# Two attention layers with sparse feed-forward parts on one core: half of a causal term cut to the last 64 keys of its block

## The chip, the cores and the metric

The kernel runs on one core of a Trainium2 chip. The metric is the time of one execution on the device in microseconds (us). It was run three times before the change: median 749.93 us, lowest 748.12, highest 750.44. Engines: PE is TensorE (its weight loads are shown apart, as PEld), DVE is VectorE, ACT is ScalarE, POOL is GpSimd, SP only issues DMAs. PE writes into banks of PSUM (PB[n], 128 partitions of 512 fp32 columns).

## The reference, cut to what matters

Two layers, each with attention and a sparse feed-forward part, on 4 sequences of 256 tokens with 256 features. In both layers attention has 16 heads of 16 features and 4 groups of keys and values, and a query sees only keys up to its own position:

```python
scores = jnp.einsum('bhqd,bhkd->bhqk', q, k) * (1.0 / np.sqrt(d))
causal = jnp.triu(jnp.ones((s, s), dtype=bool), k=1)
scores = jnp.where(causal[None, None, :, :], -jnp.inf, scores)
attn = jax.nn.softmax(scores, axis=-1)
out = jnp.einsum('bhqk,bhkd->bhqd', attn, v)
```

The feed-forward parts (routed experts in layer 0, low-rank adapted experts in layer 1) are not touched.

## The kernel before, in words

Everything stays on one core, and the order of the work on each engine is written out by hand, with semaphores between the engines. Attention takes the stages at 26 to 107 us (layer 0) and 411 to 492 us (layer 1); the same code, `attention(l)`, runs in both.

The softmax needs the largest score of each query ahead of the exponentials, so the scores are computed twice: first with the queries on the partitions ("scores for the maximum": `scores_late` and `scores_early`, banks 4 to 7), then with the keys on the partitions and the negated maximum added (`scores_all_queries`, `scores_late_queries`, banks 0 and 1). One unit of work is a pair of banks, one for each **slot**: slot 0 has its operands on partitions 0 to 63 (`rows_of[0]`), slot 1 on partitions 64 to 127. Two matmuls with 64 rows, one for each slot, can lie in the two halves of the array.

- `scores_late(st)`: queries 128 to 255 of a sequence against all 256 keys, two heads in each slot. L1384 makes the scores. Then L1388 adds a causal term on keys 128 to 255, where the diagonal lies.
- `scores_early(n)`: queries 0 to 127 against keys 0 to 127, four heads in each slot. L1403 makes the scores, L1407 adds the causal term.

The causal term is a matmul, too: a 128 x 128 mask (0, or -1e30 for keys later than the query) as a product with an identity. Since a slot has only 64 rows, the mask takes two matmuls into the same bank, c = 0 and c = 1, each with 64 queries. The tiles are `rotated` (128 partitions x 2 x 128, bf16; the stationary operand, an identity and one rotated by 64) and `causal` (the mask rows of the same queries, moving operand, repeated over the heads with a broadcast). In partition r of half c, `rotated` chooses one query, and `causal` holds its mask over the 128 keys. On partitions 0 to 63 (slot 0), c = 0 is for queries 0 to 63 of the block and c = 1 for queries 64 to 127; on partitions 64 to 127 (slot 1) it is the other way round. The second of each slot, c = 1, raises the semaphore `a_mm0` or `a_mm1`.

DVE waits for these semaphores, slot 0 first, and takes the maxima out of the banks with one reduction per slot (`maxima`, L857) into `MX`; that raises `max`, and `max_taken` on PE waits for it two units later, ahead of writing the bank again. When all maxima of a sequence are there, `transposed_max(b)` turns them on PE (L1416), ACT negates them (L577), DVE makes their low part (L875), and `scores_all_queries` (L1436, L1439) of the next sequence waits for that. ACT takes the exponentials from the banks of the second scores (L597), POOL puts zeros above the diagonal (L406, L416), and PE multiplies with the values (`values`, L1476, L1479) and turns the result to tokens (`values_to_tokens`, L1488).

The order on PE in the steady part, for n in 0 to 7 (two groups each): all queries (2n), late scores for the maximum (2n + 5), some replication of keys and queries over the partitions (`replicate`, L1354, L1355), values (2n - 1), late queries (n), early scores for the maximum (n + 2), values to tokens, all queries (2n + 1), `transposed_max` in every second n, late scores for the maximum (2n + 6), values (2n). At the start of each layer's attention come 5 late and 2 early units with replication and the projections (`qkv`, L1272 to L1274) between them. A layer has 16 late and 8 early units.

Of the kernel before, what the change touches and what calls it, by code (L numbers as in the profile page):

```python
# [78 lines left out]
def two_layers(nc, x, wqkv0, bqkv0, wqkv1, bqkv1, wo, bo, wr, w0, we, a13, w1, out):  # L79
# [5 lines left out]
    def sem(name):  # L85
        if name not in sems:
            sems[name] = ctx.enter_context(nc.semaphore(name))
        return sems[name]

    def sb(name, shape, dt=F32):  # L90
        return ctx.enter_context(nc.sbuf_tensor(name, shape, dt))

    with ctx:
# [5 lines left out]
        rotated = sb("rotated", [128, 2, 128], BF16)  # L99
# [4 lines left out]
        causal = sb("causal", [128, 2, 128], BF16)  # L104
# [24 lines left out]
        slot = sb("slot", [128, K0 * NT], U32)  # L129
# [116 lines left out]
        def tsl(t):  # L246
            return slice(t * 128, (t + 1) * 128)
# [1019 lines left out]
        def _(pe):  # L1267
            mm = nc.tensor.matmul

            def three(out_, wh, wl, xh, xl, start, stop):  # L1270

                mm(out_, wh, xh, start=start, stop=False)  # L1272
                mm(out_, wl, xh, start=False, stop=False)  # L1273
                return mm(out_, wh, xl, start=False, stop=stop)  # L1274
# [82 lines left out]
            def attention(l):  # L1357
                rows_of = (slice(0, 64), slice(64, 128))

                def built(st):  # L1360
                    pe.wait_ge(sem("rep_act"), len(REP) * l + NREP * (st // (2 * G)) + 3 * (st % G) + 3)

                def banks_for_max(unit):

                    return [PB[A_BANKS[(2 * unit + slot) % 4]] for slot in range(2)]

                def max_taken(unit, slot):
                    if unit >= 2:
                        pe.wait_ge(sem("max"), 48 * l + 2 * unit + slot - 3)

                def scores_late(st):


                    unit, b, g = 3 * (st // 2) + st % 2, st // G, st % G
                    q, banks = b * S + 128, banks_for_max(unit)
                    built(st)
                    if unit % 6 == 1 and unit > 6:

                        pe.wait_ge(sem("nm_lo"), 2 * (4 * l + unit // 6))
                    for j in range(2):  # L1380
                        for slot, r in enumerate(rows_of):
                            if j == 0:
                                max_taken(unit, slot)
                            mm(banks[slot][:, j * S:(j + 1) * S], QS[r, 2 * g + j, q:q + 128], KS[r, g, b * S:(b + 1) * S],  # L1384
                               start=(j == 0), stop=False)
                    for c in range(2):
                        for slot, r in enumerate(rows_of):
                            last = mm(banks[slot][:].rearrange("p (j k) -> p j k", j=2)[:, :, 128:256], rotated[r, c, :],  # L1388
                                      causal[r, c, :].unsqueeze(1).broadcast_to([64, 2, 128]), start=False, stop=(c == 1))
                            if c:  # L1390
                                last.then_inc(sem(f"a_mm{slot}"), 1)

                def scores_early(n):


                    unit, b = 3 * n + 2, n // 2
                    q, banks = b * S, banks_for_max(unit)
                    for i in range(4):
                        g, j = 2 * (n % 2) + i // 2, i % 2
                        for slot, r in enumerate(rows_of):  # L1400
                            if i == 0:
                                max_taken(unit, slot)
                            mm(banks[slot][:, tsl(i)], QS[r, 2 * g + j, q:q + 128], KS[r, g, q:q + 128],  # L1403
                               start=(i == 0), stop=False)
                    for c in range(2):
                        for slot, r in enumerate(rows_of):
                            last = mm(banks[slot][:].rearrange("p (j k) -> p j k", j=4), rotated[r, c, :],  # L1407
                                      causal[r, c, :].unsqueeze(1).broadcast_to([64, 4, 128]), start=False, stop=(c == 1))
                            if c:
                                last.then_inc(sem(f"a_mm{slot}"), 1)  # L1410

# [85 lines left out]
                pe.wait_ge(sem("qkv_lo"), 6 * l + 3)  # L1497
                pe.wait_ge(sem("kvf"), 2 * l + 1)
                scores_late(0)
                replicate(l, range(6, 9))  # L1500
                scores_late(1)
                replicate(l, range(9, 12))
                scores_early(0)
                scores_late(2)
                replicate(l, (12,))
                scores_late(3)
                scores_early(1)
                qkv(l, 1, 0)
                transposed_max(0)
# [4 lines left out]
                for n in range(B * G // 2):  # L1514
                    scores_all_queries(2 * n)
                    if n == 0:
                        pe.wait_ge(sem("qkv_lo"), 6 * l + 6)
                    if 2 * n + 5 < B * G:
                        scores_late(2 * n + 5)
                    replicate(l, REP_IN_STEPS.get((n, "late"), ()))  # L1520
                    if n:
                        values(2 * n - 1)
                    scores_late_queries(n)
                    replicate(l, REP_IN_STEPS.get((n, "masked"), ()))
                    if 2 * n + 5 < B * G:
                        scores_early(n + 2)
                    replicate(l, REP_IN_STEPS.get((n, "early"), ()))
                    if n:
                        values_to_tokens(n - 1)
                    scores_all_queries(2 * n + 1)  # L1530
                    if n % 2 and (n + 1) // 2 < B:
                        transposed_max((n + 1) // 2)
                    if 2 * n + 6 < B * G:
                        scores_late(2 * n + 6)
                    replicate(l, REP_IN_STEPS.get((n, "end"), ()))
                    values(2 * n)
# [299 lines left out]

            pe.wait_ge(sem("ident"), 1)
            attention(0)
            to_features(1, 0)
            router(0, 0)  # L1840
            ffn0()

            routed()
            attention(1)
            for h in range(NC):
                pe.wait_ge(sem("att"), 8 * 1 + 4 * h + 4)
# [3 lines left out]
            for t in range(NT):  # L1850
# [3 lines left out]
                for kt in range(KT):  # L1854
                    last = three(o, XTh[:, kt, tsl(t)], XTl[:, kt, tsl(t)], woh[:, kt, :], wol[:, kt, :],
                                 kt == 0, kt == KT - 1)
# [80 lines left out]
```

## Time and profile before

| | before |
|---|---|
| three runs | 748.12, 749.93, 750.44 us |
| the profiled execution | 749.68 us |
| its span, first to last instruction | 747.8 us |
| PE busy | 661.1 us, 88% |
| DVE busy | 385.7 us, 52% |
| ACT busy | 273.3 us, 37% |
| POOL busy | 229.8 us, 31% |
| mean granted TensorE clock | 0.966 |
| chain that ended last | PE 77%, DVE 14%, ACT 3%, DMA 2% |

Busy time of PE counts each matmul from its start to its modelled end, and overlapping ones once. In the rows of a timeline, a line gives the start in us, the time from the first start to the last end of a merged group, the engine, line, operation, tiles, shape and count, and in brackets the idle time before it with what ended it. "issue" stands for no wait that the profile shows. `64*128 64x256` is a matmul with 64 rows and 128 columns of weights and 256 moving columns. A timeline with a narrow window lists the instructions that touch that window, so a count that grows from one window to the next dates a start.

### The profile page before, as it was taken

How to read it: one execution, taken by the hardware profiler on the slowest of the kernel's cores; microseconds unless marked ns; L12 is line 12 of the kernel's file. 1: busy time of each engine (PE TensorE's matmuls, PEld its weight loads, DVE VectorE, ACT ScalarE, POOL GpSimd, SP SyncE). 2: the span in 40 equal slices, each digit the busy share in tenths (PEclk: the TensorE clock that was granted, in tenths of full speed). 3: DMA queues.
4: the chain of work that ended last, by engine and by line, in shares of the span. 5: the costliest groups of instructions: out<-in, count | busy, mean ns of one | idle time of the engine just before them, and what ended most of it. 6: DMA issues, size and time to landing. Idle time of an engine off the chain costs nothing.

```text
span 747.8 us, 10720 instructions
## 1 busy us (share of the span) xinstructions
PE 661.1 (88%) x3873; PEld 477.8 (64%) x3873; DVE 385.7 (52%) x830; ACT 273.3 (37%) x486; POOL 229.8 (31%) x257
## 2 busy tenths in 40 slices
PE   1999978999989999999946999966699999799994
PEld 1756645778756666666635566654588887588873
DVE  8655853753343333333326655576934446944444
ACT  3556544343311212111123566633443333133331
POOL 7023360167002121212253033422812321823210
PEclk9999999999999999999986999997899999999999
DMA  2600028573222121212131000021011212021200
GB/s 78 215 1 2 2 108 356 206 253 110 110 79 40 32 43 30 43 29 44 15 85 35 2 1 2 2 106 63 1 43 48 79 50 77 1 76 52 71 0 29
DMA packets 20595, 48.95 MB, mean 65 GB/s; under 512 B 2368, under 2 KB 13504, under 8 KB 20544
## 3 DMA queue, kind: packets, MB, share of 16 engines
q1 hardware_dynamic: 16464, 43.11, 16.7%
q0 software_dynamic: 4080, 5.15, 4.1%
q8 instruction: 33, 0.54, 0.3%
q14 instruction: 18, 0.15, 0.1%
HBM read 37.82 MB, written 10.43 MB: 65 GB/s over the span
## 4 chain that ended last, share of the span: by engine, by line
PE 77%; DVE 14%; ACT 3%; DMA 2%; issue 1%; POOL 1%; SPq 0%; DVEq 0%
PE PB L1631 11%; PE PB L1272 11%; PE PB L1274 10%; PE PB L1273 10%; PE PB L1681 7%; PE PB L1720 5%; PE PB L1639 3%; DVE XNP L827 2%; PE PB L1354 2%; PE PB L1476 2%; PE PB L1674 2%; PE PB L1436 2%; PE PB L1355 1%; DVE MX L857 1%; PE PB L1384 1%
## 5 line engine op out<-in xcount | busy, mean ns | idle before, releaser
L377 POOL TENSOR_TENSOR W1L<-W1R,W1H 128x1024 fp32r<-128x1024 f32 (+1 forms) x28 | 52.3, 1871 | 110.1 <-ACT W1H L521 110.1
L1631 PE MATMUL PB<-WE,XGT 128*128 x184 | 84.6, 603 | 0.4 <-issue 0.4
L466 POOL DMA_INDIRECT total<-RY,out_row x23 | 36.0, 1566 | 155.8 <-DVE RY L1132 155.8
L857 DVE TENSOR_REDUCE MX<-PB 128x2 f32<-128x512 f32 (+1 forms) x96 | 60.9, 684 | 40.5 <-PE PB L1407 26.7
L691 ACT ACTIVATE RHT<-PB 128x512 f32<-128x512 f32 x23 | 13.7, 597 | 142.0 <-PE PB L1674 142.0
L597 ACT ACTIVATE P<-PB 128x512 f32<-128x512 f32 x96 | 52.1, 595 | 23.4 <-PE PB L1439 19.1
L1220 DVE TENSOR_TENSOR XM<-SK,PB 128x512 f32<-128x512 f32 x28 | 19.2, 686 | 74.1 <-PE PB L1274 42.1
L1681 PE MATMUL PB<-WE,RHT 128*128 x230 | 55.7, 389 | 0.8 <-ACT RHT L691 0.8
L1631 PEld LDWEIGHTS PB<-WE,XGT 128*128 128x128 f32 x184 | 33.9, 193 | 34.9 <-issue 34.8
L521 ACT ACTIVATE XKh<-XK 128x512 fp32r<-128x512 f32 x42 | 26.4, 632 | 78.0 <-DVE XK L1226 76.8
L1291 PE MATMUL PB<-ident,XNP 128*128 128x128 f32 x80 | 15.9, 366 | 38.9 <-DVE XNP L827 38.9
L406 POOL TENSOR_SCALAR_AFFINE_SELECT P<-P 128x256 f32<-128x256 f32 x64 | 26.2, 411 | 77.5 <-ACT P L597 75.1
L1681 PEld LDWEIGHTS PB<-WE,RHT 128*128 128x128 f32 x230 | 41.8, 190 | 12.5 <-issue 7.7
L1124 DVE COPY RHT<-PB 128x128 f32<-128x128 f32 x23 | 6.7, 292 | 65.1 <-PE PB L1674 65.1
L1291 PEld LDWEIGHTS PB<-ident,XNP 128*128 128x128 f32 x80 | 13.0, 190 | 41.0 <-DVE XNP L827 30.6
L813 DVE TENSOR_TENSOR XKl<-XK,XKh 128x512 fp32r<-128x512 f32 x42 | 29.0, 692 | 12.9 <-ACT XKh L521 12.5
L1272 PE MATMUL PB<-XKh,W1H 128*128 128x512 f32 x84 | 33.1, 394 | 1.6 <-DVE XKl L813 1.6
L377 POOL TENSOR_TENSOR WL<-WR,WH 128x768 fp32r<-128x768 f32 x10 | 18.7, 1870 | 47.4 <-ACT WH L521 47.4
L1274 PE MATMUL PB<-XKl,W1H 128*128 128x512 f32 x84 | 32.8, 390 | 0.0
L1273 PE MATMUL PB<-XKh,W1L 128*128 128x512 f32 x84 | 32.7, 389 | 0.0
L1272 PE MATMUL PB<-XTh,WH 128*128 128x512 f32 x80 | 32.2, 402 | 0.5 <-ACT counts L656 0.5
L1274 PE MATMUL PB<-XTl,WH 128*128 128x512 f32 x80 | 31.6, 395 | 0.0
(273 smaller groups left out, 1621.0 us busy)
## 6 DMA issues: line engine op xcount, KB each, us to landing
WE<-in_we SPq DMA_DIRECT2D x16, 960.0 KB
W1R<-in_w SPq DMA_DIRECT2D x14, 768.0 KB, 4.3
WR<-in_w SPq DMA_DIRECT2D x10, 384.0 KB, 3.5
slots<-empty SPq DMA_DIRECT2D x1, 2990.0 KB, 11.6
XG<-slots SPq DMA_DIRECT2D x23, 130.0 KB, 2.1
X<-in_x SPq DMA_DIRECT2D x4, 256.0 KB, 4.4
total<-X SPq DMA_DIRECT2D x1, 1024.0 KB, 4.7
X<-total SPq DMA_DIRECT2D x4, 256.0 KB, 3.6
```

Of the source, the lines that this page charges most:

```text
L377: g.tensor_tensor(dst, src, f32(hi), ALU.subtract).then_inc(sem(then), 1)
L466: g.indirect_dma_start(out=total0, out_offset=bass.IndirectOffsetOnAxis(ap=out_row[:, i % 4:i % 4 + 1], axis=0), in_=RY[:, i % 2, :], in_o ...
L597: a.activation(dst(slot), src, ACT.Exp, scale=D ** -0.5).then_inc(sem("exp"), 1)
L813: v.tensor_tensor(dst, src, f32(hi), ALU.subtract).then_inc(sem(then), 1)
L857: v.tensor_reduce(out_(slot), bank_view(PB[A_BANKS[(2 * unit + slot) % 4]][:]), axis=AX.X, op=ALU.max)\
L1272: mm(out_, wh, xh, start=start, stop=False)
L1273: mm(out_, wl, xh, start=False, stop=False)
L1274: return mm(out_, wh, xl, start=False, stop=stop)
L1291: last = nc.tensor.transpose(bank(kt)[:, tsl(t)], XN[:, 4 * h + t, tsl(kt)], ident[:])
L1631: last = mm(PB[3 * (j % 2) + n][:], XGT[:, j % 2, kt, :], cols_of(ev, kt * WGU + n * 512, 512), start=kt == 0, stop=kt == KT - 1)
L1681: last = mm(PB[7][:, 128:128 + H], RHT[:, i % 2, k, :], cols_of(before, KT * WGU + k * H, H), start=k == 0, stop=k == IT0 - 1)
L1720: last = mm(PB[w][:], a_, b_[:, w, 1, et, :], start=False, stop=(et == ET - 1 and b_ is MAl), skip_group_check=True)
```

## The change

The two places that add the causal term call a helper, `masked`, in place of the matmul. The helper takes the same operands, but for the half with the later queries (queries 64 to 127 of the block: c = 1 in slot 0, c = 0 in slot 1) it leaves out the first 64 keys, where the mask of these queries is zero throughout. So of the four matmuls of a unit, two keep their columns (256 late, 512 early) and two get half of them (128 and 256). Order, counts, semaphores and the tiles stay.

```diff
+                def masked(bank, slot, i, j, k0):
+
+                    r, first = rows_of[slot], 64 if i != slot else 0
+                    keys = bank[:].rearrange("p (j k) -> p j k", j=j)[:, :, k0 + first:k0 + 128]
+                    return mm(keys, rotated[r, i, :], causal[r, i, first:].unsqueeze(1).broadcast_to([64, j, 128 - first]),
+                              start=False, stop=(i == 1))
+
@@ scores_late @@
                     for c in range(2):
                         for slot, r in enumerate(rows_of):
-                            last = mm(banks[slot][:].rearrange("p (j k) -> p j k", j=2)[:, :, 128:256], rotated[r, c, :],
-                                      causal[r, c, :].unsqueeze(1).broadcast_to([64, 2, 128]), start=False, stop=(c == 1))
+                            last = masked(banks[slot], slot, c, 2, 128)
                             if c:
                                 last.then_inc(sem(f"a_mm{slot}"), 1)
@@ scores_early @@
                     for c in range(2):
                         for slot, r in enumerate(rows_of):
-                            last = mm(banks[slot][:].rearrange("p (j k) -> p j k", j=4), rotated[r, c, :],
-                                      causal[r, c, :].unsqueeze(1).broadcast_to([64, 4, 128]), start=False, stop=(c == 1))
+                            last = masked(banks[slot], slot, c, 4, 0)
                             if c:
                                 last.then_inc(sem(f"a_mm{slot}"), 1)
```

## Rows read from the trace of the kernel before

**Rows 1.** The page, section 1: each engine's busy us, share of the span, instructions.

```profile
PE 661.1 (88%) x3873; PEld 477.8 (64%) x3873; DVE 385.7 (52%) x830; ACT 273.3 (37%) x486; POOL 229.8 (31%) x257
```

**Rows 2.** Windows: us; busy us (count) of PE, PEld, DVE, ACT, POOL; granted clock; DMA.

```profile
26.50:43.00 16.50, 16.22 (x123) 10.50 (x121) 10.37 (x17) 7.17 (x14) 0.00 (x0) 1.00 0.37 117
...
60.00:92.00 32.00, 30.98 (x432) 20.45 (x428) 23.22 (x46) 19.40 (x38) 12.27 (x26) 1.00 0.01 2
...
445.00:477.00 32.00, 30.98 (x432) 20.44 (x428) 21.77 (x42) 19.50 (x38) 12.40 (x26) 1.00 0.01 2
```

**Rows 3.** Lines: durations min/median/max (ns), first and last start, for L1388, L1407, L1384, L1403.

```profile
L1388 PE MATMUL PB<-causal,rotated x128: 269/274/283, 27.4 to 469.8; 64*128 64x256 bf16 x128
...
L1388 PEld LDWEIGHTS PB<-causal,rotated x128: 92/95/98, 27.4 to 469.7; 64*128 64x128 bf16 x128
...
L1407 PE MATMUL PB<-causal,rotated x64: 376/381/391, 32.1 to 472.2; 64*128 64x512 bf16 x64
...
L1384 PE MATMUL PB<-KS,QS x128: 271/278/464, 27.1 to 469.6; 64*128 64x256 f32 x128
...
L1403 PE MATMUL PB<-KS,QS x128: 268/272/326, 31.6 to 471.9; 64*128 64x128 f32 x128
...
L1403 PEld LDWEIGHTS PB<-KS,QS x128: 182/188/188, 31.6 to 471.8; 64*128 64x128 f32 x128
```

**Rows 4.** Timeline, windows ending at 83.00 and at 83.30: an unstaggered late unit, its successor.

```profile
82.89 0.28 PE L1388 MATMUL PB<-causal,rotated 64*128 64x256 bf16 x2
...
82.89 0.39 PE L1388 MATMUL PB<-causal,rotated 64*128 64x256 bf16 x4
...
83.22 0.13 PEld L1476 LDWEIGHTS PB<-P,VAP 128*17 128x17 f32 x8 [0.21 <-issue]
```

**Rows 5.** Timeline, PE, windows 34.6 to 35.2 and 35.6 to 36.1: L1403 behind a wait.

```profile
34.69 0.32 PE L1403 MATMUL PB<-KS,QS 64*128 64x128 f32 x1
...
35.29 0.66 PE L1403 MATMUL PB<-KS,QS 64*128 64x128 f32 x7 [0.27 <-DVE MX L857]
```

**Rows 6.** Timeline, PE: staggered units, and matmuls of 512 and 256 columns together.

```profile
35.68 0.71 PE L1407 MATMUL PB<-causal,rotated 64*128 64x512 bf16 x4
...
61.72 0.56 PE L1436 MATMUL PB<-QS,KS 64*128 64x512 f32 x2
...
62.05 0.28 PE L1439 MATMUL PB<-NM,HOT 64*128 64x256 f32 x1
...
62.53 0.46 PE L1388 MATMUL PB<-causal,rotated 64*128 64x256 bf16 x4
...
78.61 0.45 PE L1388 MATMUL PB<-causal,rotated 64*128 64x256 bf16 x4
```

**Rows 7.** Timeline, 59.0 to 61.9 and 73.7 to 77.9: two batch changes of layer 0.

```profile
59.65 0.38 PEld L1416 LDWEIGHTS PB<-ident,MX 128*32 128x32 f32 x16
...
73.75 0.60 PE L1407 MATMUL PB<-causal,rotated 64*128 64x512 bf16 x4
...
74.28 0.42 PEld L1488 LDWEIGHTS PB<-ident,OTS 128*128 128x128 f32 x4 [0.42 <-issue]
...
74.39 1.29 DVE L857 TENSOR_REDUCE MX<-PB 128x4 f32<-128x512 f32 x2 [1.94 <-PE PB L1407]
...
75.73 0.38 PEld L1416 LDWEIGHTS PB<-ident,MX 128*32 128x32 f32 x16 [0.34 <-DVE MX L857]
...
76.44 0.39 ACT L577 ACTIVATE NM<-PB 128x256 fp32r<-128x256 f32 x1 [2.32 <-PE PB L1416]
...
77.79 0.25 PEld L1436 LDWEIGHTS PB<-QS,KS 64*128 64x128 f32 x2 [0.26 <-DVE NM L875]
```

**Rows 8.** Timeline, start of attention in layer 0: DVE behind the early unit at 32.10.

```profile
32.75 4.28 DVE L857 TENSOR_REDUCE MX<-PB 128x4 f32<-128x512 f32 x7 [1.34 <-PE PB L1407]
```

**Rows 9.** Timeline, 84.7 to 86: the exponentials and the scores that wait for them.

```profile
84.76 1.09 ACT L597 ACTIVATE P<-PB 128x512 f32<-128x512 f32 x2 [0.82 <-PE PB L1439]
...
85.89 0.19 PEld L1454 LDWEIGHTS PB<-QS,KS 64*128 64x128 f32 x2 [0.21 <-ACT P L597]
```

## The prediction

> **What bounds the kernel now.** I read the page first: PE is busy for 88% of the span its weight loads for 64%, and no other engine for more than 52% [rows 1]. The windows of the stages come next. The edited matmuls run only in the two attention stages, and there PE is busy 16.22 of 16.50 us at the start and 30.98 of 32.00 us in the steady part, at a granted clock of 1.00, which is 2.4 GHz [rows 2]. So PE sets the pace of these stages, and removing work from it is the right kind of edit. The question is how much of the removed work lies in the way of the next instruction. That can't be read from busy time. I therefore went on to the view by line, for the durations, and to the timeline in very narrow windows, because the edited matmuls run in pairs: slot 0 on partitions 0 to 63, slot 1 on partitions 64 to 127.
>
> **The change part by part.** No instruction is added or removed. There are 128 matmuls at L1388 and 64 at L1407 over both layers, four to a unit of scores, so 32 late and 16 early units [rows 3]. In each unit the order of issue is slot 0 term 0, slot 1 term 0, slot 0 term 1, slot 1 term 1. After the change the term with the earlier queries keeps its length (F, full) and the one with the later queries has half the columns (H). Slot 0 has the earlier queries in term 0 and slot 1 has them in term 1, so the order becomes F, H, H, F.
>
> The price of a column: L1407 with 512 columns takes 381 ns and L1388 with 256 takes 274 ns, so 256 columns are 107 ns and 128 are 53 ns [rows 3]. A late F shortened to H gives up 53 ns, an early one 107 ns. If every slot's saving shortened the path, it would be 32 x 53 + 16 x 107 ns = 3.4 us. That is the upper bound.
>
> _The pair._ In most units the two slots start together: in a window that ends 0.11 us after the first start there are two matmuls of L1388, and the whole four span 0.39 us, which is one duration of 0.28 plus one step of 0.11 to 0.12 [rows 4]. So the wall cost of a unit is two steps of a full column count, not four. In the new order each pair is one F and one H. The first pair's H ends early, but the slot that it frees has nothing until slot 0's second matmul, ahead of it in the program, has started, and that one waits for slot 0's F. The start of the fourth matmul, an F, then comes at the same moment as now, and so does the end of the unit. What follows on PE uses another shape of the array and starts 0.33 us after the start of the unit, about 0.2 us after the last pair's start [rows 4]: it waits for the last of the four. So an unstaggered unit saves **nothing** on PE.
>
> This rests on starts in program order across the two halves of the array. The trace shows that order where a wait holds a matmul back: at 34.69 us the first L1403 of slot 0 runs alone and the other seven all start from 35.29 us, though only slot 1's next one waits for DVE and slot 0's half is free [rows 5]. It doesn't show it for a half that is merely busy, which is why I keep a rival for it.
>
> The Trainium skill, page "TensorE: Matmul & The Clock Gate", section "Part 3: Packing small matmuls — row/col tiling", has matmuls start and end strictly in program order, even on different row groups; by it the unstaggered unit gains 0, and without it up to 53 or 107 ns.
>
> _The staggered units._ In some units slot 1 runs behind slot 0 by d: the unit at 62.53 us spans 0.46 us instead of 0.39 (d = 0.07), that at 78.61 us 0.45 (0.06), and the early one at 35.68 us 0.71 against 0.60 for an unstaggered one (d = 0.11) [rows 6, 7]. There slot 1 is late by d because its own first matmul is in its way. When that becomes an H, its second catches up with slot 0: it gains the smaller of d and the saving, so 53, 53 and 107 ns. All three are followed by PE work that waits for nothing else. A fourth (34.32 us, late) is followed by the wait on DVE of [rows 5] and counts nothing.
>
> _The earlier signal for slot 0._ Slot 0's second matmul is now an H, and it is the one that tells DVE that the maximum may be taken. In every early unit that signal comes 107 ns sooner, staggered or not. Mostly DVE has time in hand. It matters in three places per layer. Twice, the last early unit of a batch feeds a chain in which each step waits for the one before: DVE idle until L1407, two reductions, PE's L1416, ACT's L577, DVE's L875, PE's L1436 [rows 7]. PE's weight loads stood idle for 0.34 us ahead of L1416, where a plain switch costs 0.21 us [rows 4, 7], so 0.13 us can be won there, more than 0.107. There are two such places per layer (75.73 us and, with 0.33 us, 89.06), and each gives 107 ns. The third is the start of attention: DVE is idle until the early unit at 32.10 us and then works through seven reductions without a pause [rows 8], and PE waits for them at 35.29 us [rows 5]: 107 ns more. At the first batch change (59.65 us) L1416 has no such wait, and I count nothing [rows 7].
>
> _The sum._ Per layer 107 + 107 (start) + 53 + 53 (staggered) + 107 + 107 (batch changes) = 534 ns; the second layer's windows show the same counts and PE time [rows 2], and its units lie in the same pattern, so 1.07 us in all. The profiled execution took 749.68 us (the span of 747.8 us and 1.9 around it, both in the table of times): 748.6. The median of the three runs is 749.93, so the same sum there gives **748.8 us**.
>
> _What is costed at nothing, with bounds._ The access pattern changes from runs of 128 columns to runs of 64. The nearest rows: four runs (L1407) cost the same per column as two (L1388), since 107 ns for 256 columns is full rate [rows 3]; below nothing isn't possible, and above I allow the whole late saving. The same bound comes from the shortest matmul in sight: L1403 with 128 columns takes 272 ns where L1384 with 256 takes 278, so fp32 weights (188 ns a load) hide a shorter stream [rows 3]. If H behaved like that, the late units would give about 5 ns instead of 53 and the sum would be 0.9 us. I take 53, because these weights are bf16, 95 ns a load [rows 3], and load ahead. Nothing moves on any DMA queue, and no wait is added.
>
> Time given back later: the exponentials. At 84.76 us two of them take 1.09 us and end at 85.85, and PE's L1454 starts at 85.89, named as waiting for them [rows 9]. PE and ACT arrive there together, so what PE saves in the unit between them would be lost; no term of my sum lies in such a unit.
>
> **The rivals.**
> _The halves are independent_ (chance 0.17). Slot 1's second F starts as soon as its H ends, and every unit ends 53 or 107 ns sooner. For it: halves that are busy are not shown to block each other. Against it: [rows 5]. Units ahead of a wait for an exponential, a replicated operand or the negated maximum lose it again; over my sum five late and two early units per layer remain, 5 x 53 + 2 x 107 = 479 ns, so 2.0 us in all: 747.9 us. The Trainium skill, page "TensorEngine Tiling (Array Packing)", section "Key Properties", says that tiles operate independently and can load weights and multiply in parallel; by it the time would be this rival's.
>
> _Nothing is left_ (0.12). The signal gains are absorbed by work that DVE or ACT has queued, or H costs what F costs: 749.9 us, at most 0.3 us below.
>
> _A mixed pair doesn't overlap_ (0.05), the one on the slow side. If a half-length matmul beside a full one made them run one after the other, a late unit would cost 107 ns more and an early one 213 ns: 32 x 107 + 16 x 213 = 6.8 us, 756.7 us. It decides as soon as the members of a pair start more than about 0.05 us apart. Against it: two matmuls of 512 columns start at 61.72 us and run for 0.56 us together, and one of 256 columns starts beside them at 62.05 us and takes its usual 0.28 [rows 6].
>
> _The forecast_ has 0.62; the remaining 0.04 are for a shift elsewhere, to either side.
>
> **How the numbers follow.** Likeliest 748.8. The range must reach the independent halves (747.9) and no gain (749.9); the three runs before lie between 748.12 and 750.44, so I widen each end by some 0.7 us: 747.2 to 750.6. About 0.3%, or 2.2 us, is what a measurement of this kernel can tell from no change. The forecast and the empty case lie inside it. Independent halves lie at 2.0 us, near the edge, so half of that rival counts as faster: 0.1 with the rest. Slower is the unoverlapped pair and some of the rest, 0.06. Same: 0.84.
>
> **What the profile after will show.** L1388 in two forms of some 274 and 220 ns, L1407 of 381 and 274. The right mechanism: an unstaggered unit of four still followed by its successor after 0.33 us (late) and 0.53 us (early) [rows 4, 7], the fourth matmul starting 0.12 or 0.23 us after the first. Independent halves: successor after 0.28 and 0.42 us. Signal: the first reduction after an early unit starts about 0.53 us after that unit's start instead of 0.64 [rows 7]. The idle time ahead of L1416 at the batch changes falls from 0.34 to about 0.23 us. A spread of the pair's starts above 0.05 us would prove the slow rival. The forecast fails if attention shortens by clearly more than 0.6 us a layer, or not at all.

## The result, and the profile after

The change made the kernel faster by more than the range allowed: 745.33 us median against 749.57 before (ten runs of each), ratio 0.995, interval 0.9929 to 0.9971. Forecast were 748.8 us in a range of 747.2 to 750.6, and a chance of 0.84 for no difference that can be told from noise. Two more sets of times of the same kernel gave 0.9959 (0.9938 to 0.998) and 0.9956 (0.9932 to 0.998), with medians of 745.87 and 747.85 us; the last of these lies inside the range.

The changed kernel scatters more than the one before. Its ten runs lie between 742.68 and 751.4 us, those of before between 748.12 and 750.49, and the execution that was profiled is the slowest of the ten: 751.4 us, a span of 749.6, a mean granted clock of 0.957. So total against total of the two profiles misleads, and the profile after is read stage by stage. Line numbers below L1360 are as before; the two causal matmuls are now both L1367 (in the helper), and the later lines have moved by some: L1384 is L1391, L1403 is L1409, L1416 is L1421, L1436 is L1441, L1439 is L1444, L1454 is L1459, L1476 is L1481, L1488 is L1493.

First the pair of slots, in the timeline of PE of the changed kernel, with windows that end at 81.07, 81.12 and 81.18 us, and then the successor. It is the unstaggered late unit that answers to [rows 4]:

```profile
81.02 0.28 PE L1367 MATMUL PB<-causal,rotated 64*128 64x256 bf16 x2
...
81.02 0.34 PE L1367 MATMUL PB<-causal,rotated 64*128 64x256 bf16 x3
...
81.02 0.34 PE L1367 MATMUL PB<-causal,rotated 64*128 64x256 bf16 x4
...
81.29 0.13 PEld L1481 LDWEIGHTS PB<-P,VAP 128*17 128x17 f32 x8 [0.16 <-issue]
```

Two start at once, as before. But a third one is there before 81.12 us, at most 0.1 us after the first, and the successor comes 0.27 us after the unit's start and not 0.33. The other unstaggered late units of layer 0 have their successor after 0.26 or 0.27 us, too.

The batch change of layer 0 that answers to [rows 7]:

```profile
72.14 0.50 PE L1367 MATMUL PB<-causal,rotated 64*128 64x512 bf16 x4
...
72.58 0.42 PEld L1493 LDWEIGHTS PB<-ident,OTS 128*128 128x128 f32 x4 [0.32 <-issue]
...
72.68 1.29 DVE L857 TENSOR_REDUCE MX<-PB 128x4 f32<-128x512 f32 x2 [1.89 <-PE PB L1367]
...
74.02 0.38 PEld L1421 LDWEIGHTS PB<-ident,MX 128*32 128x32 f32 x16 [0.33 <-DVE MX L857]
...
76.08 0.25 PEld L1441 LDWEIGHTS PB<-QS,KS 64*128 64x128 f32 x2 [0.31 <-DVE NM L875]
```

The early unit is 0.50 us long instead of 0.60, its successor follows after 0.44 us instead of 0.53, and DVE's first reduction after 0.54 us instead of 0.64, as forecast for the signal. The chain to L1421 is 0.10 us shorter, too (1.88 instead of 1.98 us from the unit's start). PE's idle time ahead of it stays at 0.33: PE itself arrives 0.10 us sooner as well, so the 0.23 us that I forecast there didn't come.

Then the clock. Windows of the tail of the first attention (92 to 100 us) and of the start of the second (425 to 440 us), first of the kernel before, then of the changed one; columns as in [rows 2]:

```profile
92.00:100.00 8.00, 7.00 (x88) 4.41 (x80) 2.25 (x9) 5.22 (x10) 4.94 (x10) 1.00 0.00 0
...
425.00:440.00 15.00, 13.41 (x122) 8.24 (x122) 8.44 (x14) 10.39 (x18) 3.67 (x8) 1.00 0.01 1
```

```profile
92.00:100.00 8.00, 7.02 (x65) 4.03 (x64) 1.49 (x4) 4.42 (x9) 4.07 (x10) 0.79 0.01 2
...
425.00:440.00 15.00, 13.41 (x97) 8.37 (x95) 5.77 (x10) 9.06 (x15) 2.86 (x6) 0.77 0.00 1
```

A granted clock of 0.79 over 8 us is 2 x 0.21 x 8 = 3.4 us at half clock (1.2 GHz), and 0.77 over 15 us is 6.9 us. Before, both windows ran at full clock. PE is as busy in wall time (13.41 us in both second windows) but gets through 97 matmuls there instead of 122, although the second attention had begun 1.25 us sooner. In this execution the change was paid back inside its own stages.

### The profile page after: what moved, and what is told of

It is laid out like the page before. It is cut to its first block, busy times and chain, and to the rows that moved or that the text cites. A ratio compares the mean times of both kernels' runs of the same rounds, so it can differ in the third digit from the quotient of the medians.

```text
span 749.6 us, 10720 instructions
## 1 busy us (share of the span) xinstructions
PE 663.1 (88%) x3873; PEld 480.4 (64%) x3873; DVE 385.6 (51%) x830; ACT 273.8 (37%) x486; POOL 229.7 (31%) x257
## 4 chain that ended last, share of the span: by engine, by line
PE 76%; DVE 14%; ACT 5%; DMA 2%; issue 1%; POOL 1%; SPq 0%; DVEq 0%
PE PB L1636 11%; PE PB L1272 11%; PE PB L1274 10%; PE PB L1273 10%; PE PB L1686 7%; PE PB L1725 5%; PE PB L1644 3%; DVE XNP L827 2%; PE PB L1481 2%; PE PB L1354 2%; PE PB L1679 2%; PE PB L1441 2%; PE PB L1355 1%; DVE MX L857 1%; ACT P L597 1%
## 5 line engine op out<-in xcount | busy, mean ns | idle before, releaser
L857 DVE TENSOR_REDUCE MX<-PB 128x2 f32<-128x512 f32 (+1 forms) x96 | 60.7, 685 | 41.4 <-PE PB L1367 41.3
L1636 PEld LDWEIGHTS PB<-WE,XGT 128*128 128x128 f32 x184 | 34.0, 194 | 34.7 <-issue 34.6
L1273 PE MATMUL PB<-XTh,WL 128*128 128x512 f32 x80 | 31.5, 394 | 0.0
```

Source lines behind the costliest of these rows:

```text
L857: v.tensor_reduce(out_(slot), bank_view(PB[A_BANKS[(2 * unit + slot) % 4]][:]), axis=AX.X, op=ALU.max)\
L1636: last = mm(PB[3 * (j % 2) + n][:], XGT[:, j % 2, kt, :], cols_of(ev, kt * WGU + n * 512, 512), start=kt == 0, stop=kt == KT - 1)
```

## The experiments

Each kernel was timed beside the kernel before, 8 to 12 runs of it against 19 to 35 of before. Besides the ratio I use one length per layer from each profile, from the start of the first of the 24 causal units to the start of the last. For the kernel before and for the paired order (below) the rows of the timeline of PE are:

```profile
27.43 0.39 PE L1388 MATMUL PB<-causal,rotated 64*128 64x256 bf16 x4
...
87.08 0.61 PE L1407 MATMUL PB<-causal,rotated 64*128 64x512 bf16 x4
...
412.04 0.39 PE L1388 MATMUL PB<-causal,rotated 64*128 64x256 bf16 x4
...
471.98 0.61 PE L1407 MATMUL PB<-causal,rotated 64*128 64x512 bf16 x4
```

```profile
27.08 0.34 PE L1367 MATMUL PB<-causal,rotated 64*128 64x256 bf16 x4
...
85.66 0.50 PE L1367 MATMUL PB<-causal,rotated 64*128 64x512 bf16 x4
...
406.39 0.34 PE L1367 MATMUL PB<-causal,rotated 64*128 64x256 bf16 x4
...
465.32 0.50 PE L1367 MATMUL PB<-causal,rotated 64*128 64x512 bf16 x4
```

So 59.65 and 59.94 us before, 58.58 and 58.93 with the new lengths: 1.07 and 1.01 us shorter. The same subtraction for the other kernels of this kind:

```text
kernel                     layer 0  layer 1  ratio (interval)         mean clock
before, again               59.63    59.91   1.0008 (0.9993, 1.0023)   0.966
changed, first profile      58.57    61.91*  0.995  (0.9929, 0.9971)   0.969
changed, second             58.54    60.43*  0.9959 (0.9938, 0.998)    0.970
changed, third              58.56    61.91*  0.9956 (0.9932, 0.998)    0.967
paired order                58.58    58.93   0.9968 (0.9944, 0.9992)   0.969
only slot 0                 59.42    59.72   0.9995 (0.9978, 1.0012)   0.966
only slot 1                 59.40    59.70   1.0009 (0.9991, 1.0028)   0.965
late units only             59.10    59.44   0.9988 (0.9971, 1.0005)   0.967
early units only            59.10    59.42   0.9987 (0.9973, 1.0)      0.968
* with 3.4 us (second) or 6.8 us (first, third) at half clock inside
```

**The changed kernel again**, without an edit, for a second profile:

> The changed kernel once more, for a second profile and for more times with their granted clocks. Theory A (the two halves of the array are served independently): a late unit is followed by its successor 0.27 us after its start and an early one 0.43 us (before: 0.32 and 0.53), the two attention stages together are 2.0 to 2.5 us shorter, and what the total moves beyond that goes with the granted clock: executions with a mean clock near that of before (0.966) lie about 2.4 us below before, those at 0.972 lower by 1 to 3 us more. Theory B (starts in program order across the halves, my forecast): late unit 0.32, early 0.53, both stages together 1.1 us shorter. Theory C (the total of the after kernel is one distribution that has nothing to do with the clock): times don't follow the granted clock. The total: A 744 to 748, B 748.5.

Units are as in the first profile (successor after 0.27 and 0.43 us), so theory B falls. The first layer is 1.1 us shorter, like in the paired order. The second is 60.43 us with 3.4 us at half clock inside, and 61.91 with 6.8 in the other two profiles: (60.43 - 58.93) / 3.4 = 0.44 us lost per us at half clock. So the second layer of the changed kernel was never profiled at full clock; its own gain there is taken from the paired order. The twelve times follow the clock, from 742.89 us (0.974) to 750.79 (0.962), so theory C falls as well.

**The paired order.** Slot 1 takes its terms the other way round:

```diff
-                            last = masked(banks[slot], slot, c, 2, 128)
+                            last = masked(banks[slot], slot, c ^ slot, 2, 128)
```

The same is done in the early units, and the flag `stop` moves to the term that is now last.

> Slot 1 takes its two terms the other way round, so the order of issue is full, full, half, half instead of full, half, half, full; all columns are those of the changed kernel. Theory A (halves independent): each slot still streams one full and one half, the unit ends at the same time, so the attention stages and the time equal those of the changed kernel within 0.3%, late unit 0.27, early 0.43 us. Theory B (program order): the matched pairs save 53 and 107 ns in every unit, which the mixed order can't, so this kernel would be 2 us faster than the changed one if the changed one saved only 1.1 us.

The same lengths, and a late unit again 0.34 us long with its successor 0.27 us after its start. Whether the two full terms meet or not makes no difference that shows; the sum of each slot is the same in both orders. That is theory A.

**Only slot 0, only slot 1.** The condition in the helper becomes one slot:

```diff
-                    r, first = rows_of[slot], 64 if i != slot else 0
+                    r, first = rows_of[slot], 64 if (slot, i) == (0, 1) else 0
```

and `(1, 0)` for the other.

> Only slot 0 has the shortened term; slot 1 streams two full ones as before. Theory A: no unit ends earlier on PE (successor after 0.32 and 0.53 us), what is left is the earlier signal of slot 0: 3 places per layer x 107 ns = 0.6 us in all, 0.1%. Theory B gives the same 0.6 us here. If PE's saving were counted by total columns and not by the longer slot, half of the gain of the attention stages (1.2 us) would be seen and the successor would come at 0.30 and 0.48 us.

> Only slot 1 has the shortened term, slot 0 streams two full ones. Theory A: slot 0 ends last in unstaggered units, so nothing there; in the staggered ones slot 1 is late and gains 53, 53 and 107 ns per layer: 0.4 us in all. Theory B: the same 0.4 us. If total columns counted, 1.2 us.

With slot 0 alone the first late unit keeps 0.39 us and its successor's distance (0.32). What is left is 0.23 and 0.22 us a layer. Slot 1 alone gives 0.25 and 0.24 us. That is 0.45 us for both layers in the one case and 0.49 in the other. Expected were 0.6 and 0.4, but a third of the 0.6, the place behind the last early unit, lies outside this length, so 0.43 each is what to compare with. The two don't add up to the changed kernel: 0.5 us a layer apart, 1.1 together. A unit lasts as long as its longer half, and only when both halves are shorter does it end sooner. Neither total differs from before by more than its interval.

The case with slot 1 alone also shows which matmul starts early. Its first late unit, windows ending at 26.11, 26.15 and 26.25 us:

```profile
26.07 0.28 PE L1367 MATMUL PB<-causal,rotated 64*128 64x256 bf16 x2
...
26.07 0.34 PE L1367 MATMUL PB<-causal,rotated 64*128 64x256 bf16 x3
...
26.07 0.39 PE L1367 MATMUL PB<-causal,rotated 64*128 64x256 bf16 x4
```

The third to start is there before 26.15 us, at most 0.08 us after the first. Slot 0's first has 256 columns, and before, one such step took 0.11 to 0.12 us, so it can't be slot 0's second, which is the third in the program. It is slot 1's second, the fourth in the program, which has overtaken it. The unit still takes 0.39 us, because slot 0 has two full terms.

**Late units only, early units only.** The condition gets `and j == 2` or `and j == 4`.

> Only the late units (L1388 of before) have the short term, the early ones stream full terms. Theory A: 32 units, each with its successor 0.27 us after its start instead of 0.32, some of it lost ahead of waits: both attention stages together 1.0 to 1.4 us shorter, successor of an early unit still at 0.53 us. Theory B: 0.2 us (only staggered units). If the clock's share comes with the time saved, the total is 1.3 to 2 us below before.

> Only the early units (L1407 of before) have the short term. Theory A: 16 units of 107 ns, 1.7 us at most, some of it lost ahead of waits: both attention stages 1.0 to 1.5 us shorter; late unit still 0.32 us. Theory B: 0.9 us (signal at three places a layer plus one staggered unit). If both parts add up, e6 and e7 together give the 2.4 us of the changed kernel.

Late units give 0.55 and 0.50 us, early ones 0.55 and 0.52, each inside what theory A expected for the attention stages (1.0 to 1.4 and 1.0 to 1.5 us). The sums, 1.10 and 1.02, are those of the changed kernel in layer 0 (1.08 to 1.11) and of the paired order in layer 1 (1.01). In the totals neither part is clear of noise: both intervals of the ratio reach 1.0 or past it.

**Before again, and the changed kernel with the time given back.** The second has five needless matmuls per layer in a place where PE is on the path:

```diff
+                if h == 1 and i == 0:
+                    for _ in range(5):
+                        mm(PB[QKV_BANKS[h][i]][:], wqh[:, 0, tsl(m)], XTh[:, 0, cols(h)], start=True, stop=True)
```

> The kernel before under a label of its own, for a second profile of it. Theory A (independent halves, plus a granted clock that follows where the idle stretches fall): ratio 1.000, mean clock 0.965, and half-clock stretches in places other than in the first profile (one near 110 us or none, none inside attention between 425 and 440 us). Theory D (the extra gain of the changed kernel beyond 2.4 us is chance in the sampling of the clock): mean clock of this label as often 0.969 as 0.965.

> The changed kernel with five needless matmuls of 512 columns (0.23 us each, 1.17 us) per layer ahead of the second half's projections, in a bank that the real ones then overwrite. PE is on the path there, so the attention stages are about as long as before (2.35 us given back). Theory A with a clock that follows the timing of what comes after attention: mean clock falls back to 0.965 and the time to that of before, 749 to 750 us. Theory E (the clock gain comes from the smaller number of columns in attention itself): the mean clock stays at 0.969 and the time is 748 us.

Before again is no different from before. With the fillers the changed kernel's two lengths are 59.69 and 60.08 us, so the attention time is given back in full. The ratio is 0.9995 (0.998 to 1.001) and the mean clock 0.966: both are back at the values of before, as theory A has it. Only the clock speaks against E (0.969): its 748 us lies inside the interval, with 748.63 before in this set. The added matmuls are columns as well, so this doesn't separate the time from the columns.

**No causal term at all in the scores for the maximum.** L1367 is left out of both kinds of units, and the last score matmul raises the semaphore. The maximum may then be that of a key the query can't see. The softmax stays what it is as long as nothing underflows, and the zeros above the diagonal come from POOL as before.

```diff
-                    for c in range(2):
-                        for slot, r in enumerate(rows_of):
-                            last = masked(banks[slot], slot, c, 2, 128)
-                            if c:
-                                last.then_inc(sem(f"a_mm{slot}"), 1)
+                            if j:
+                                last.then_inc(sem(f"a_mm{slot}"), 1)
```

> The scores for the maximum get no causal term at all: L1388 and L1407 of before are gone, the last score matmul of each slot raises the semaphore, and the maximum is taken over keys that the query may not see, too. A softmax is the same for any number taken off as its maximum, as long as the exponentials don't underflow, so nothing of the result changes but rounding. Theory A (PE is the bound and the exponentials are next): by PE alone 16 x 0.24 + 8 x 0.45 = 7.4 us per layer relative to before; but the loop scores, exponentials, next scores takes 1.9 us for each pair of banks whatever PE saves, and that is where late units already stand, so mostly the early units' steps shorten: 3 to 4 us per layer, total 741 to 744 us. Theory F (PE alone is the bound, the exponentials follow): 14 us or more less than before, 735 us.

Ratio 0.9961 (0.9939 to 0.9982): no better than the change, with all 192 causal matmuls gone. The median of 746.12 us misses both theories (741 to 744, and 735). Its mean clock is 0.956, the lowest of all. In layer 0, in the order before and then this kernel, from the first reduction to the last transposed maximum:

```profile
27.85 0.69 DVE L857 TENSOR_REDUCE MX<-PB 128x2 f32<-128x512 f32 x1 [2.08 <-PE PB L1388]
...
89.07 0.32 PE L1416 MATMUL PB<-ident,MX 128*32 128x128 f32 x4
```

```profile
27.10 0.69 DVE L857 TENSOR_REDUCE MX<-PB 128x2 f32<-128x512 f32 x1 [1.83 <-PE PB L1391]
...
85.38 0.65 PE L1415 MATMUL PB<-ident,MX 128*32 128x128 f32 x16
```

61.22 against 58.28 us, 2.9 us less, although a half-clock stretch lies inside. That is just below the 3 to 4 us expected for a layer. The windows of this kernel show that stretch and those of the second layer:

```profile
24.00:44.00 20.00, 18.57 (x108) 12.63 (x108) 12.62 (x21) 10.48 (x21) 1.04 (x3) 0.91 0.41 128
411.00:426.00 15.00, 13.57 (x84) 8.78 (x82) 10.77 (x19) 6.51 (x11) 0.15 (x1) 0.89 0.00 1
425.00:440.00 15.00, 14.21 (x106) 9.10 (x104) 5.91 (x10) 9.63 (x19) 3.67 (x8) 0.77 0.00 1
```

There is half clock in three places of attention where the profiles of the kernel before have none. In the second layer, where they add up to some 10 us, the time from the start of the first reduction for the maximum to that of the last is 60.9 us against 60.7 before: nothing is left of the gain in this execution.

**The changed kernel a third time:**

> The changed kernel a third time, beside a run of the kernel before on this chip. Theory A with a clock that follows the timing: attention again 1.2 us shorter per layer where no half-clock stretch falls into it, mean clock near 0.969, and the time higher by more than 0.3 us for each us spent at half clock; executions differ mainly in whether a half-clock stretch falls into the start of the second attention (before: none there) or its end. Theory D (chance): mean clock at 0.965 and the ratio at 0.9968 (2.4 us).

The ratio is again 0.9956; the mean clock is 0.967, between the two expectations, and D's ratio of 0.9968 lies in the interval (0.9932 to 0.998), so this run doesn't decide between them.

**Matmuls that nobody reads, put where PE waits anyway** (512 columns each; three after the first scores for the exponentials, three ahead of the thirteenth, one ahead of each pair of banks in the last steps), once in the changed kernel and once in the one without causal terms:

```diff
+                def idle_work(bank, k):
+                    for _ in range(k):
+                        mm(PB[bank][:], rotated[:, 0, :], causal[:, 0, :].unsqueeze(1).broadcast_to([128, 4, 128]),
+                           start=True, stop=True)
```

> The changed kernel, with matmuls of 512 columns whose result nobody reads put on PE only where it waits for another engine anyway: three after the first scores for the exponentials of a layer (PE waits 0.9 us there), three ahead of the thirteenth (0.8 us), and one ahead of each pair of banks in the last steps, where PE waits about 0.4 us for an exponential. Theory A with a clock that follows what PE does (G): no half-clock stretch falls into attention any more (in the three profiles of the changed kernel one of 3.4 us at 94.5 us in two, and 3.4 or 6.8 us at 427 to 436 us in all), executions above 748 us become rare, the median falls to 743 to 744 us, ratio 0.992. Against it (H): the clock in attention doesn't depend on these idle places, the ratio stays at 0.9955 or rises by the matmuls' own time, at most 0.2%.

> The kernel without any causal term in the scores for the maximum, with the same idle-time matmuls. At full clock its attention was some 4 us a layer shorter than before in the first layer's profile (the changed kernel 1.1 to 1.2), but its mean granted clock was 0.956. G: part of the clock comes back and the median falls below 744 us. H: it stays at 746 us, since its half-clock stretches also fall to 34 and 417 us, where none of the added matmuls is near.

In the profile of the changed kernel with idle-time work both attention windows stand at full clock:

```profile
88.00:100.00 12.00, 10.96 (x116) 6.72 (x117) 5.01 (x16) 7.30 (x15) 6.99 (x14) 1.00 0.01 1
...
425.00:440.00 15.00, 14.10 (x138) 8.52 (x136) 7.08 (x12) 11.65 (x21) 4.68 (x10) 1.00 0.01 2
```

Its twelve times lie between 744.09 and 748.4 us. None is above 749 us, but only 5 of 34 are in the changed kernel, so in twelve that can be chance; above 748 us are two of twelve, against 7 of 34. The ratio of 0.9963 (0.9948 to 0.9977) and the median of 747.06 us are what H expects and not G's 743 to 744. The other kernel has 0.9949 (0.993 to 0.9969) and a clock of 0.959; its median of 745.97 us is H's 746, too. Neither beats the changed kernel beyond its interval. In the profile of that other kernel the time from the first to the last reduction is 57.6 and 58.0 us in the two layers, against 60.4 and 60.7 before: with less half clock in the second layer than without the idle work, the missing causal terms give 2.7 us there.

## Why the prediction was wrong, point by point

**The step that failed** is the pair: "The first pair's H ends early, but the slot that it frees has nothing until slot 0's second matmul, ahead of it in the program, has started", and so "an unstaggered unit saves **nothing** on PE". The halves are served independently. With slot 1 alone, slot 1's second matmul starts at most 0.08 us after the unit's start, past one that is ahead of it in the program; in the changed kernel a third matmul is there after at most 0.1 us, and late and early units end 0.05 and 0.10 us sooner. What I had taken for evidence was a matmul held back by a semaphore [rows 5]. That wait held back all seven matmuls behind it, of both slots; a busy half held back only its own. I had written that the trace doesn't show the second case and gave it 0.17, too little for a case without a row against it. The Trainium skill has both sides: the page "TensorEngine Tiling (Array Packing)", section "Key Properties", is borne out by these runs. The strict program order of the page "TensorE: Matmul & The Clock Gate", section "Part 3: Packing small matmuls — row/col tiling", is not, for halves with unequal columns; there the measurement decides.

**The size of that rival** held: 0.534 + 0.479 = 1.01 us per layer. The last 107 ns of this sum lie behind the last unit's start, which leaves 0.91 for the length in the table; measured were 1.07 and 1.01 in the paired order and 1.08 to 1.11 in layer 0 of the changed kernel. From the first unit to L1416 behind the last one, where the whole sum applies, layer 0 is 61.63 us before and 60.46 in the paired order, 1.17 less. One item of it was wrong without harm. I let units ahead of an exponential lose their gain. They keep some: from the unit at 67.28 us to the next, with a wait for an exponential between, it is 1.84 us, and 1.90 before (68.82 to 70.72 us). The next unit is then staggered (0.40 us long instead of 0.34):

```profile
67.28 0.34 PE L1367 MATMUL PB<-causal,rotated 64*128 64x256 bf16 x4
...
68.32 0.54 PE L1441 MATMUL PB<-QS,KS 64*128 64x512 f32 x2
...
69.12 0.40 PE L1367 MATMUL PB<-causal,rotated 64*128 64x256 bf16 x4
```

**What held.** The staggered units gained what was counted, but for another reason: the late one at 61.04 us (62.53 before) has its successor after 0.33 us and not 0.39, yet its stagger is still there (0.40 us long, and 0.34 without one). Slot 1 doesn't catch up; both slots end sooner. The price of a column, 107 ns for 256: an early unit is 0.10 us shorter. The half terms with bf16 weights do cost what their columns cost (the shortest matmul of the changed L1367 takes 216 ns, about 53 less than one of 256 columns), and runs of 64 columns are not dearer. The earlier signal reaches DVE 0.10 us sooner. The two one-slot kernels give 0.45 and 0.49 us, near the 0.43 us that each of the forecast's two kinds of terms has within the measured length. Mixed pairs overlap: two matmuls of the unit at 81.02 us are there within 0.05 us, so the slow rival is out.

**What was missing** is what happens outside the edit. With the rival in place of the failed step the forecast would have been 747.9 us (the forecast's own sum is 748.86 and not 748.8, which changes nothing), still inside the range; the first median of 745.33 us lies 1.9 us below the low end, and of the two later ones 747.85 is inside again. At full clock attention explains 2.1 us between the first and the last unit, and some 0.1 us a layer more with the last unit itself; the ratios stand for 3.1 to 3.7 us. The intervals of all three still include 0.9968, which would be 2.4 us, so the excess is not beyond doubt. And in its own three profiles the changed kernel doesn't even have these 2.1 us: its two lengths together are 0.9 us longer, 0.6 us shorter and 0.9 us longer than before, because of the half clock in layer 1.

The parts of six profiles show where the rest of the time moves (us; from the first instruction to the first causal unit, between the first and last unit of each layer, and between and behind them):

```text
profile            span   ahead  layer 0  between  layer 1  behind
before             747.8  27.4    59.65    325.0    59.94    275.8
before, again      746.3  28.0    59.63    320.6    59.91    278.2
changed, first     749.6  26.6    58.57    325.6    61.91    276.9
changed, second    744.3  27.4    58.54    322.3    60.43    275.6
changed, third     750.0  26.3    58.56    325.6    61.91    277.6
paired order       740.8  27.1    58.58    320.7    58.93    275.5
```

Between the two attentions, where no kernel has an edit but in the last unit itself, the kernel before itself takes 325.0 us in one profile and 320.6 in the other, 4.4 us apart, twice what the change gives. The profiles with 325 us have two half-clock stretches there, at 108 and at 212 to 214 us; the others have neither. In the windows of before and of the second profile of the changed kernel the first of them shows:

```profile
106.00:116.00 10.00, 7.33 (x32) 4.92 (x30) 6.16 (x17) 1.83 (x4) 4.91 (x4) 0.83 0.93 365
...
106.00:116.00 10.00, 6.10 (x30) 3.89 (x31) 6.26 (x17) 1.77 (x4) 3.64 (x4) 1.00 0.97 403
```

So a difference of two profiles says little about the change, and I priced everything at the clock of one. Over the timed executions, 34 of the changed kernel and the 110 of before from the four sets of experiments, sorted by mean granted clock:

```text
mean clock        before: runs, mean us   changed: runs, mean us
up to 0.963            31, 749.68              5, 751.13
0.964 to 0.971         79, 749.11             17, 746.67
0.972 and above         0                     12, 743.91
```

In the middle band the difference is 749.11 - 746.67 = 2.4 us, about the attention's share. A third of the changed kernel's executions get a clock that before never got, and gain more. Five get a low one and are slower than before; two of the three profiles of the changed kernel are such. On the mean the changed kernel is 2.9 us below before (746.35 against 749.27). This is an association and no proof: the change may itself decide into which band an execution falls, and the times of before hardly follow the mean clock (0.6 us between its two bands), while those of the changed kernel move by 7 us. Where the half-clock stretches fall seems to matter more than how many they are. Why some executions are granted more stays open; that the gain goes back when the time is given back (fillers) speaks for the timing of what follows, no more. My range allowed for the scatter of before alone, and its low end, 747.2, was short for this reason and for the first.

## What to carry to other kernels

When two matmuls share the array on different rows, sum the columns per half, and take the longer sum as the unit's length. The two orders tried here gave the same length (58.57 and 58.58 us in layer 0), and shortening one half alone gave less than a quarter of shortening both (0.23 to 0.25 against 1.1 us). Don't read what a busy unit does from what a semaphore wait does. And where PE's work is thinned out, look at the times and the granted clock of many executions, of the kernel before, too, and not at one profile: leaving out all causal terms gained no more in the total than halving some.

## What the runs showed of the hardware that was not expected

A matmul on one half of the array starts ahead of an older one that waits for the other half (at most 0.08 us after the unit's start in the kernel with slot 1 alone, where program order would give 0.11 to 0.12). The mean granted clock differed in both directions between kernels with less PE work and before: 0.969 with a quarter of the causal columns gone, 0.956 with all of them gone, 0.965 before. Stages that no edit touched differed by 4.4 us between two profiles of the kernel before, with and without two half-clock stretches of 3.4 us each. An execution of one and the same kernel can differ by 9.8 us (742.18 to 751.98) at mean clocks of 0.975 and 0.957.
